# A 128-step software pipeline: written out step by step, or two register loops over most of its steps

## The chip, the cores and the metric

The kernel runs on one NeuronCore of a Trainium2 chip. The metric is the device time of one execution in microseconds (us). The kernel before was run three times: 3349.0, 3356.7 and 3358.81 us, median 3356.7 us. One of these executions was recorded by the hardware profiler; every row below is from it.

The engines have these names: PE is TensorE's matmuls, PEld its weight loads, DVE is VectorE, ACT is ScalarE, POOL is GpSimd and SP is SyncE, which here only issues DMAs. Each engine takes its instructions from a program of its own, in order, and the engines meet only through semaphores.

## The reference

Four layers in a row over 16 sequences of 512 tokens with 128 features: a differential attention, a grouped attention with a mixture of experts, a stack of eight linear-attention blocks, and a ternary feed-forward layer. The change lies in the third. Its reference, cut to what matters:

```python
x = x + _L1_attn_ref(_layernorm(x), ...)
...
for i in range(8):                                   # NUM_BLOCKS
    residual = x
    Q = fmap(x @ Wq[i] + bq[i]); K = fmap(x @ Wk[i] + bk[i])     # fmap(t) = elu(t) + 1
    value = x @ Wv[i] + bv[i]
    KV = sum over the sequence of K * value;  Ksum = sum over the sequence of K
    V = Q * KV / (Q * Ksum + 1e-6)
    x = _ln(gelu(V @ Wo[i] + bo[i]) + residual, ln1_s[i], ln1_b[i])
    residual = x
    x = _ln(gelu(gelu(x @ W1[i] + b1[i]) @ W2[i] + b2[i]) + residual, ln2_s[i], ln2_b[i])
```

## The kernel before, in words

The function `linear_blocks` does all eight blocks for all 16 sequences. One item of work is one block of one sequence (512 tokens by 128 features); item number i is block i // 16 of sequence i % 16, so there are NG = 128 items. The state of a sequence stays in SBUF (`XC`), features on the partitions.

The items run through a pipeline of six stages. Step g does stage 0 of item g, stage 1 of item g - 1, and so on to stage 5 of item g - 5. Each of PE, ACT, POOL and DVE has a function `part(g, old, on)` with its own share of a step, and `steps(eng, part, ternary)` (L2528) calls it for g = 0 to 132. Nothing reorders this: the order in which Python calls the engines' methods is the order in the program, and waits are written by hand.

What one step holds on each engine, with the names that the rows use:

- PE: projections K, Q and V of item g (L2547 to L2549, three matmuls each, from the split operands `lb_xs` and `lb_wqkv`); the turn back of the first layer norm, `turn_z1` (L2581); the last matmul of `down` of the step before (L2630); `attention_out` (L2589); `up_high` (L2615, L2616) and `up_low` (L2621) into `lb_H`, four times; `turn_z2` (L2602), `turn_y2` (L2574) and `turn_y1` (L2595); three matmuls of `down`.
- DVE: centre the first layer norm (`lb_z1`, L2866), the attention's product (`lb_att`, L2883), `lb_x1` (L2891), centre the second (`lb_z2`, L2866), the elu pieces (L2901 to L2911), the statistics of both norms (L2858, L2861), and `lb_fq` (L2919).
- ACT: logarithm and two exponentials, a table load, `lb_ao` (L2729), the new state `XC` (L2735), four pieces of `lb_h` (L2742) and `lb_ff` (L2753).
- POOL: split the state (L2787, L2790) and `lb_x1` (L2797, L2800) into a high and a low part, the two residual sums (`lb_y1` L2813, `lb_y2` L2824), and two reciprocal roots (L2777, L2779).

PSUM bank `lb_M1` is shared in turn by `turn_z1`, `attention_out` and `turn_y1` and their readers, `lb_M2` by `turn_z2` and `turn_y2`. So `turn_y2` waits until ACT has read `turn_z2` (semaphore x_ready), and `attention_out` until DVE has read `turn_z1` (x1_ready).

The helpers take i as a Python integer or as a register. The parity of a buffer, the block number for a parameter column and the semaphore's value all come from it:

```python
def block_of(i):
    return i // NB if isinstance(i, int) else i >> SHIFT
def state(i):
    b = i % NB if isinstance(i, int) else i & (NB - 1)
```

Of the kernel before, what the change touches and what calls it, by code (L numbers as in the profile page):

```python
# [2398 lines left out]
def linear_blocks(nc, C, R, XC, NBLK, NB):  # L2399
# [3 lines left out]
    NG = NBLK * NB  # L2403
# [4 lines left out]
    with ExitStack() as ctx:  # L2408
# [119 lines left out]
        def steps(eng, part, ternary):  # L2528


            def fixed(g):
                part(g, g + 1 >= NB, lambda k: 0 <= g - k < NG)
            for g in range(NG):
                fixed(g)
            for g in range(NG, NG + 5):
                fixed(g)
                ternary(g - NG)
# [5 lines left out]
        def pe_program(pe):  # L2543
# [120 lines left out]
            def ternary(k):  # L2664
# [20 lines left out]
                if k == 3:  # L2685
# [4 lines left out]
                    last.then_inc(wfcT_filled, 1)  # L2690

            steps(pe, part, ternary)

        def act_program(act):
# [64 lines left out]
            def ternary(k):  # L2759
# [7 lines left out]
                if k == 3:  # L2767
                    act.wait_ge(wfcT_filled, 1)
                    act.activation(W["wfcT"][:, :, :], Q[:, :].rearrange("p (k n) -> p k n", k=KC),
                                   ACT.Copy)  # L2770

            steps(act, part, ternary)

        def pool_program(pool):
# [57 lines left out]
            def ternary(k):  # L2832
# [11 lines left out]
                if k == 1:  # L2844
# [6 lines left out]
                    pool.tensor_scalar(ti, ti, W["scl"][:, 4:5], None, ALU.mult).then_inc(wpr_ready, 1)  # L2851

            steps(pool, part, ternary)

        def dve_program(v):
# [291 lines left out]
```

## Time and profile before

| what | us |
|---|---|
| median of the three runs | 3356.7 |
| the profiled execution | 3349.0 |
| its span, first to last instruction | 3347.3 |
| first matmul of step 0 to first matmul of step 127 of the pipeline | 1707.9 to 3135.0 |
| PE, DVE, ACT, POOL busy, share of the span | 90%, 76%, 67%, 62% |

The profiled execution's own time lies 1.7 us above its span. The pipeline of `linear_blocks` takes a little over two fifths of it. Busy time is the union of the instructions of an engine; register, branch, semaphore and wait instructions leave no rows and count as idle.

### The profile page before, as it was taken

What the parts mean: (1) busy time and instruction counts of PE and PEld (TensorE: products, weight loads), DVE (VectorE), ACT (ScalarE), POOL (GpSimd) and SP (SyncE); (2) the same over time, 40 slices, a digit from 0 to 9 for tenths busy, and PEclk for the clock granted to TensorE, in tenths of its full rate; (3) what the DMA queues carried; (4) which work ended last, traced back from release to release, by engine and by line L of the source; (5) the groups of instructions that cost most, each with busy time, mean ns of one, the idle gap of its engine ahead of it and who ended that gap; (6) DMA issues with size and microseconds to landing.
All of it is one profiled execution on the core that took longest, in us unless ns stands there. A gap on an engine that the chain in (4) does not pass through costs nothing. (4 is left out here: it accounts for less than half of the span.)

```text
span 3347.3 us, 68031 instructions
## 1 busy us (share of the span) xinstructions
PE 3008.8 (90%) x23510; PEld 1845.0 (55%) x23510; DVE 2537.3 (76%) x6953; ACT 2255.3 (67%) x3096; POOL 2059.3 (62%) x2319
## 2 busy tenths in 40 slices
PE   5999996799999987599369999999999999999879
PEld 2555553355555554356236666666666666666556
DVE  4666663888888883344569999999999999999754
ACT  4777773365556556233468888888888888888723
POOL 3444443245455543466658888887887878888733
PEclk8999997699999999799679999999999999999989
DMA  4444444222322220575310000000000000000001
GB/s 104 115 102 115 120 100 85 56 59 66 68 60 51 66 69 20 144 251 158 113 36 1 16 1 16 1 6 10 6 11 1 16 1 16 1 16 1 1 16 36
DMA packets 178773, 178.26 MB, mean 53 GB/s; under 512 B 18660, under 2 KB 159167, under 8 KB 178334
## 3 DMA queue, kind: packets, MB, share of 16 engines
q1 hardware_dynamic: 169342, 157.03, 18.7%
q0 software_dynamic: 9088, 16.88, 1.5%
q8 instruction: 189, 3.10, 0.4%
q14 instruction: 154, 1.26, 0.1%
HBM read 99.74 MB, written 75.86 MB: 52 GB/s over the span
## 5 line engine op out<-in xcount | busy, mean ns | idle before, releaser
L547 ACT ACTIVATE ga_PT<-ga_S 128x1024 f32<-128x1024 f32 (+1 forms) x384 | 336.4, 880 | 261.5 <-PE ga_S L374 261.2
L2630 PE MATMUL lb_FF<-lb_h,lb_w 128*128 128x512 f32 x1024 | 480.9, 592 | 0.0
L2742 ACT ACTIVATE lb_h<-lb_H,lb_prm 128x512 f32<-128x512 f32 x512 | 337.7, 685 | 46.3 <-PE lb_H L2621 44.1
L2866 DVE TENSOR_SCALAR lb_z<-lb_M,lb_mv,lb_rstd 128x128 f32<-128x128 f32 x1024 | 345.1, 399 | 4.3 <-POOL lb_rstd L2779 3.8
L2779 POOL TENSOR_TENSOR lb_rstd<-lb_rstd,half 128x4 f32<-128x4 f32 x256 | 260.8, 1019 | 36.9 <-issue 0.9
L2630 PEld LDWEIGHTS lb_FF<-lb_h,lb_w 128*128 128x128 f32 x1024 | 193.4, 189 | 145.3 <-issue 91.9
L2615 PE MATMUL lb_H<-lb_x1s,lb_w 128*128 128x512 f32 x512 | 264.6, 517 | 5.1 <-issue 5.1
L1522 POOL TENSOR_SCALAR_AFFINE_SELECT da_PT<-da_PT 128x1024 f32<-128x1024 f32 x128 | 145.8, 1144 | 197.3 <-ACT da_PT L1452 197.3
L2858 DVE BATCH_NORM_STATS2 lb_stats<-lb_M 128x6 f32<-128x128 f32 x1024 | 225.7, 281 | 24.9 <-PE lb_M L2574 13.6
L1457 ACT ACTIVATE da_PT<-da_SY 128x1536 f32<-128x1536 f32 x128 | 185.2, 1447 | 70.2 <-PE da_SY L1327 69.0
L1951 POOL DMA_INDIRECT moe_ys<-moe_y,moe_dest x156 | 153.6, 984 | 103.6 <-DVE moe_y L1921 63.2
L2621 PE MATMUL lb_H<-lb_x1s,lb_w 128*128 128x512 f32 x512 | 214.3, 419 | 2.2 <-POOL lb_x1s L2800 2.1
L2813 POOL TENSOR_TENSOR lb_y<-lb_ao,XC 128x512 f32<-128x512 f32 x128 | 192.7, 1506 | 37.8 <-ACT lb_ao L2729 37.4
L2616 PE MATMUL lb_H<-lb_x1s,lb_w 128*128 128x512 f32 x512 | 202.8, 396 | 0.0
L409 PE MATMUL ga_O<-ga_PT,ga_V 128*32 128x128 f32 (+2 forms) x3584 | 200.8, 338 | 0.0
L1339 PE MATMUL da_O<-da_PT,da_V 128*32 128x128 f32 (+2 forms) x3584 | 191.7, 326 | 3.8 <-ACT da_PT L1457 2.3
L374 PE MATMUL ga_S<-ga_qT,ga_kT 51*128 51x128 bf16 (+2 forms) x1792 | 141.2, 251 | 43.4 <-DVE ga_bm L765 29.4
L2790 POOL TENSOR_TENSOR lb_xs<-XC,lb_xs 128x512 fp32r<-128x512 f32 x128 | 165.5, 1293 | 20.9 <-issue 20.6
L2800 POOL TENSOR_TENSOR lb_x1s<-lb_x,lb_x1s 128x512 fp32r<-128x512 f32 x128 | 165.0, 1289 | 21.3 <-issue 21.3
L672 POOL DMA_INDIRECT moe_xs<-ga_rows,slot x128 | 128.1, 1001 | 73.7 <-issue 41.9
L765 DVE TENSOR_REDUCE ga_bm<-ga_S 128x8 f32<-128x1024 f32 x128 | 156.1, 1220 | 19.3 <-PE ga_S L398 18.2
L2723 ACT ACT_TABLE_LOAD x130 | 166.8, 1283 | 2.3
(352 smaller groups left out, 8336.1 us busy)
## 6 DMA issues: line engine op xcount, KB each, us to landing
moe_w<-experts_dram SPq DMA_DIRECT2D x39, 384.0 KB, 3.3
da_qT<-da_stq SPq DMA_DIRECT2D x64, 192.0 KB, 4.2
da_kT<-da_stk SPq DMA_DIRECT2D x64, 192.0 KB, 5.0
ga_qT<-ga_stq SPq DMA_DIRECT2D x32, 384.0 KB, 6.3
moe_x<-moe_xs SPq DMA_DIRECT2D x39, 258.0 KB, 4.0
tc_g<-moe_ys SPq DMA_DIRECT2D x32, 256.0 KB, 3.3
lb_split<-moe_parts SPq DMA_DIRECT2D x8, 896.0 KB, 5.7
da_stq<-da_parts SPq DMA_DIRECT2D x16, 384.0 KB, 2.4
```

Source lines behind the costliest of these rows:

```text
L409: last = pe.matmul(O[32 * c:32 * c + 32, q0:q0 + cols], V[:, (n // 4) % BUF, j, n % 4, :], PT[:, (2 * n + c // 2) % RING, c % 2, o:o + col ...
L547: act.activation(PT[:, n % RING, :, lo:hi], score_banks(u)[:, :, 0:hi - lo], ACT.Exp, scale=SCALE).then_inc(probs, 1)
L1339: last = pe.matmul(O[32 * c:32 * c + 32, q0:q0 + cols], V[:, (n // 4) % 2, j, 2 * (n % 4) + c % 2, :], PT[:, (2 * n + c // 2) % RING, c % ...
L2615: pe.matmul(H[:, k % 2, :], w1[:, 0, k, :], x1s[:, 0, :], start=True, stop=False)
L2616: pe.matmul(H[:, k % 2, :], w1[:, 1, k, :], x1s[:, 0, :], start=False, stop=False)
L2621: pe.matmul(H[:, k % 2, :], w1[:, 0, k, :], x1s[:, 1, :], start=False, stop=True).then_inc(h_filled, 1)
L2630: pe.matmul(FF[:, :], w2[:, k, :], h[:, k, :], start=(k == 0), stop=(k == KC - 1)).then_inc(ff_filled, 1)
L2742: act.activation(h[:, k, :], H[:, k % 2, :], ACT.Gelu_apprx_tanh, bias=col(FB1 + k, i)).then_inc(h_ready, 1)
L2779: pool.tensor_tensor(out[:, :], out[:, :], C["half"][:, 0:NT], ALU.pow).then_inc(done, 1)
L2813: pool.tensor_tensor(y1[:, :], ao[:, :], state(i), ALU.add).then_inc(y1_ready, 1)
L2858: v.bn_stats(stats[:, t, :], M[:, t * P:(t + 1) * P])
L2866: last = v.tensor_scalar(z[:, t, :], M[:, t * P:(t + 1) * P], mv[:, t, 0:1], rstd[:, t:t + 1], ALU.subtract, ALU.mult)
```

## The change

`steps` keeps steps 0 to 4, 15, 127 and 128 to 132 written out. Steps 5 to 14 become one loop whose counter g is a register of each engine, and steps 16 to 126 a second one: 10 and 111 passes. 121 of the 133 steps then run from a loop body.

```diff
             def fixed(g):
                 part(g, g + 1 >= NB, lambda k: 0 <= g - k < NG)
-            for g in range(NG):
+            for g in range(5):
                 fixed(g)
+            with eng.Fori(5, NB - 1) as g:
+                part(g, False, lambda k: True)
+            fixed(NB - 1)
+            with eng.Fori(NB, NG - 1) as g:
+                part(g, True, lambda k: True)
+            fixed(NG - 1)
             for g in range(NG, NG + 5):
                 fixed(g)
                 ternary(g - NG)
```

The work and its order are the same on every engine. What is new are instructions that compute on registers. In the built program a REGISTER_ALU is one such operation (a semaphore's value, a parity); an ISA row in a loop body is a group of up to four of them fused into one instruction (an address from g: shift, times four, plus base); COMPARE_AND_BRANCH closes a pass. The lines of the changed kernel stand 6 higher than those of before.

VectorE, one step of before, from `lb_z1` on (M1 and M2 are the two banks):

```order
L2866 TENSOR_SCALAR lb_z1<-lb_M1,lb_mv1,lb_rstd1 128x128 x4
L2883 SCALAR_TENSOR_TENSOR lb_att<-lb_fq,lb_kvsum,lb_rt 128x512
L2891 TENSOR_SCALAR lb_x1<-lb_M1,lb_prm 128x512
L2866 TENSOR_SCALAR lb_z2<-lb_M2,lb_mv2,lb_rstd2 128x128 x4
L2901 TENSOR_SCALAR lb_ek<-lb_ek 128x512
```

The same place in the second loop, from the head of the body:

```order
L2538 ISA
L2881 REGISTER_ALU
L2872 TENSOR_SCALAR lb_z1<-lb_M1,lb_mv1,lb_rstd1 128x128 x4
L2889 SCALAR_TENSOR_TENSOR lb_att<-lb_fq,lb_kvsum,lb_rt 128x512
L2896 REGISTER_ALU
L2897 REGISTER_ALU
L2897 ISA x2
L2897 TENSOR_SCALAR lb_x1<-lb_M1,lb_prm 128x512
L2901 REGISTER_ALU
L2903 REGISTER_ALU
L2872 TENSOR_SCALAR lb_z2<-lb_M2,lb_mv2,lb_rstd2 128x128 x4
```

Four register instructions now stand right ahead of `lb_x1`; in the built program the first of them (L2896) carries the wait for `turn_z1`, which before was held by `lb_x1` itself. In the rest of the body one ISA stands ahead of each of L2911, L2917 and L2925, and a REGISTER_ALU and the branch at the end: 14 register instructions and branches in all.

ScalarE around the state `XC`, before:

```order
L2723 ACT_TABLE_LOAD
L2729 ACTIVATE lb_ao<-lb_M1,lb_prm 128x512
L2735 ACTIVATE XC<-lb_M2,lb_prm 128x512
L2742 ACTIVATE lb_h<-lb_H,lb_prm 128x512 x2
```

and in the second loop:

```order
L2729 ACT_TABLE_LOAD
L2735 ISA
L2735 ACTIVATE lb_ao<-lb_M1,lb_prm 128x512
L2740 REGISTER_ALU
L2741 ISA x2
L2741 REGISTER_ALU
L2741 ISA
L2741 ACTIVATE XC<-lb_M2,lb_prm 128x512
L2745 ISA
L2747 REGISTER_ALU
L2748 ISA
L2748 ACTIVATE lb_h<-lb_H,lb_prm 128x512
```

Of the five ahead of `XC` the second (the first of the two ISA) carries the wait for `turn_z2`; it and the three behind it come after that wait. 25 register instructions and branches are in ACT's body.

GpSimd around the split of `lb_x1`, before:

```order
L2787 CAST lb_xs<-XC 128x512
L2797 CAST lb_x1s<-lb_x1 128x512
L2800 TENSOR_TENSOR lb_x1s<-lb_x1,lb_x1s 128x512
L2813 TENSOR_TENSOR lb_y1<-lb_ao,XC 128x512
```

and in the second loop:

```order
L2793 COPY lb_xs<-XC 128x512
L2800 REGISTER_ALU
L2802 ISA
L2803 REGISTER_ALU
L2803 ISA
L2803 COPY lb_x1s<-lb_x1 128x512
L2806 TENSOR_TENSOR lb_x1s<-lb_x1,lb_x1s 128x512
L2819 REGISTER_ALU
L2819 ISA
L2819 TENSOR_TENSOR lb_y1<-lb_ao,XC 128x512
```

Here L2802 carries the wait for `lb_x1`, and the REGISTER_ALU of L2819 the one for `lb_ao`. POOL's body has 18 register instructions and branches, PE's has 16, none of them between the three matmuls of one product but for one ISA inside K's.

## Rows read from the trace of the kernel before

**Rows 1.** The page: engines' busy time, and tenths of 40 slices of the span.
```profile
PE 3008.8 (90%) x23510; PEld 1845.0 (55%) x23510; DVE 2537.3 (76%) x6953; ACT 2255.3 (67%) x3096; POOL 2059.3 (62%) x2319
PE   5999996799999987599369999999999999999879
PEclk8999997699999999799679999999999999999989
```

**Rows 2.** K's first matmul, all 128 steps: ns min/median/max, first and last start.
```profile
L2547 PE MATMUL lb_K<-lb_xs,lb_wqkv x128: 471/802/802, 1707.9 to 3135.0; 128*128 128x512 f32 x128
```

**Rows 3.** Busy time by engine (instructions) from 1785.6 to 3135 us; then PEclk, DMA share, GB/s.
```profile
1785.60:3135.00 1349.40, 1343.54 (x5623) 879.75 (x5621) 1277.49 (x4070) 1165.40 (x1555) 1083.72 (x1196) 1.00 0.03 7
```

**Rows 4.** Waits from 2000 to 3100 us: us in total, times, longest.
```profile
ACT lb_ao L2729 <- PE lb_M L2589: 84.8, 98, 1.7
POOL lb_rstd L2777 <- DVE lb_mv L2861: 84.0, 98, 2.3
...
POOL lb_x1s L2797 <- DVE lb_x L2891: 48.7, 97, 0.5
PEld lb_M L2589 <- issue: 46.6, 194, 0.3
PEld lb_M L2574 <- issue: 41.5, 96, 0.4
...
ACT XC L2735 <- PE lb_M L2602: 20.7, 98, 0.2
...
DVE lb_att L2883 <- ACT lb_rt L2707: 6.2, 37, 0.4
...
DVE lb_mv L2861 <- issue: 1.6, 6, 0.4
DVE lb_fq L2919 <- issue: 0.7, 2, 0.4
```

**Rows 5.** DVE's timeline, parts of one step: start, length, line, operands, idle before.
```profile
2807.72 1.34 DVE L2866 TENSOR_SCALAR lb_z<-lb_M,lb_mv,lb_rstd 128x128 f32<-128x128 f32 x4
2809.20 0.75 DVE L2883 SCALAR_TENSOR_TENSOR lb_att<-lb_fq,lb_kvsum,lb_rt 128x512 f32<-128x512 f32 x1
2810.07 0.81 DVE L2891 TENSOR_SCALAR lb_x<-lb_M,lb_prm 128x512 f32<-128x512 f32 x1
...
2814.04 0.75 DVE L2905 SCALAR_TENSOR_TENSOR lb_fk<-lb_K,lb_prm,lb_ek 128x512 f32<-128x512 f32 x1 [0.43 <-issue]
...
2818.78 0.38 DVE L2861 BATCH_NORM_AGGREGATE lb_mv<-lb_stats 128x2 f32<-128x6 f32 x4
```

**Rows 6.** Timeline of all engines in one step, the chain through x1 and XC.
```profile
2402.72 0.60 PE L2581 MATMUL lb_M<-ident,lb_z 128*128 128x128 f32 x4
2403.36 0.81 DVE L2891 TENSOR_SCALAR lb_x<-lb_M,lb_prm 128x512 f32<-128x512 f32 x1
2404.23 0.61 POOL L2797 CAST lb_x1s<-lb_x 128x512 fp32r<-128x512 f32 x1 [0.52 <-DVE lb_x L2891]
2405.01 1.28 POOL L2800 TENSOR_TENSOR lb_x1s<-lb_x,lb_x1s 128x512 fp32r<-128x512 f32 x1 [0.16 <-issue]
2405.17 0.80 PE L2615 MATMUL lb_H<-lb_x1s,lb_w 128*128 128x512 f32 x1
2406.03 0.60 PE L2602 MATMUL lb_M<-ident,lb_z 128*128 128x128 f32 x4
2406.36 0.19 PEld L2621 LDWEIGHTS lb_H<-lb_x1s,lb_w 128*128 128x128 f32 x1
2406.67 0.78 ACT L2735 ACTIVATE XC<-lb_M,lb_prm 128x512 f32<-128x512 f32 x1 [0.21 <-PE lb_M L2602]
2407.57 0.42 PEld L2574 LDWEIGHTS lb_M<-ident,lb_y 128*128 128x128 f32 x4 [0.43 <-issue]
```

**Rows 7.** SP's DMA issues at the start of the expert stage: start, length.
```profile
1377.73 0.39 SPq L1961 DMA_DIRECT2D moe_x<-moe_xs  x1
1378.87 0.34 SPq L1965 DMA_DIRECT2D moe_w<-experts_dram  x1
1379.25 0.43 SPq L1972 DMA_DIRECT2D moe_raw<-bqkv_dram  x1
```

**Rows 8.** Instruction fetches (packets, MB, share of 16 engines), 2000 to 3100 us.
```profile
q8 instruction: 38, 0.62, 0.2%
q14 instruction: 65, 0.53, 0.2%
```

**Rows 9.** The smallest store from 1180 to 1200 us: KB, us from issue to landing.
```profile
ga_stk<-ga_partsK SPq DMA_DIRECT2D x1, 32.0 KB, 1.6
```

## The prediction

> **What bounds the kernel now.** I read the page first, then only the stage that the change touches. The page has PE busy nine tenths of the span [rows 1], but that is a mean over five stages; the change lies in one of them. K's first matmul occurs once a step, so its first and last start give the step: (3135.0 - 1707.9) / 127 = 11.24 us [rows 2]. In the steady part, 1349.4 us or 120 steps, PE is busy 1343.5 us (99.6%), DVE 1277.5 (94.7%), ACT 1165.4 (86%) and POOL 1083.7 (80%), at the full granted clock of 1.00 [rows 3]. So per step PE is idle 0.05 us, DVE 0.60, ACT 1.5 and POOL 2.2 us.
>
> The waits say which of these idle times is slack. ACT's sits almost wholly ahead of `lb_ao` (84.8 us over 98 steps), POOL's ahead of the roots and of the split of x1: these two wait for others. DVE hardly waits for anybody: 6.2 us for ACT in 1100 us [rows 4]. Its 0.60 us is instead in gaps of about 0.1 us: one behind each of the four drains in a step, one ahead of `lb_att`, one ahead of `lb_x1` (2809.20 + 0.75 = 2809.95, `lb_x1` starts 2810.07) [rows 5]. The reader is to see two bounds that lie within 0.1 us of each other: PE, which streams without a gap, and DVE, which has work at every moment and pays only for the hand-over from one instruction to the next.
>
> The third thing to see is how tight the links between them are [rows 6]. `turn_z1` ends at 2402.72 + 0.60 = 2403.32 and `lb_x1` starts at 2403.36. `lb_x1` ends 2404.17, POOL starts at 2404.23; its high half ends 2404.84 and PE takes it at 2405.17 (0.33 us to spare), its low half ends 2406.29 and PE loads for it at 2406.36 (0.07 to spare). `turn_z2` ends 2406.63, ACT starts `XC` at 2406.67 and ends 2407.45, PE starts `turn_y2` at 2407.57, and here the weight load has already been idle 0.43 us, 96 times in the stretch [rows 4]. Every handover takes 0.04 to 0.12 us. Nothing in the stage can absorb a later handover on these two paths beyond the 0.33 and 0.07 us.
>
> **The change part by part.** It removes no engine work and moves none. What it removes: some 90% of the stage's code, so most of the instruction fetches, 38 + 65 packets in 1100 us [rows 8]. DVE's odd gaps of 0.4 us (as the 0.43 us "issue" ahead of L2905 [rows 5]) come 1.6 us in six and 0.7 us in two in 1100 us [rows 4]; if they are fetches, all of them going is worth about 2.3 us per 1100, so 3 us over 121 steps. I book -3.
>
> What it adds: per step 14 register instructions and branches on DVE, 16 on PE, 25 on ACT, 18 on POOL, 121 times. Their unit price u does not show directly, since they leave no rows. It is bounded by SP. Between two DMA issues of the expert stage stand a load of a register and three ISA of the register kind: 1377.73 + 0.39 = 1378.12 to 1378.87 is 0.75 us. Between two issues with nothing between them 1379.21 to 1379.25 is 0.04 us [rows 7]. So u is at most 0.25 us (the load free), 0.19 with equal shares, and at least 0.04. A plain REGISTER_ALU does one operation where an ISA does up to four, and the load goes to memory, so both push u below 0.19. I take u = 0.11 as a mean over both kinds, near the middle of 0.04 and 0.19; both stay in the range.
>
> Most of the added instructions cost nothing: one that stands ahead of its engine's next instruction while the engine still works on the last is covered. Those that matter stand behind a wait or a drain, because then the engine is empty.
>
> On DVE: ahead of `lb_x1` four, all behind the wait for `turn_z1`, where DVE has nothing left to do (+4u). Ahead of L2905 and of L2919 one each, behind a drain (+2u). Ahead of L2911 one, covered by L2908 (0.42 us). Ahead of `lb_z2` and `lb_ek` three, covered by `lb_x1` and `lb_z2`. At the end of the pass an add, the branch, an ISA and an add, of which the four L2861 (0.38 us [rows 5], but dispatched one by one behind the last drain) cover some 0.2 us: +4u - 0.2. Sum 10u - 0.2 = 0.90 us per step. It adds in full, as DVE has no wait to give up.
>
> On PE's path: `lb_x1` later by 4u, POOL's split by 3u more (L2802 to L2803, behind the wait), so the high half arrives 7u - 0.33 = 0.44 us late. `turn_z2` stands behind it in PE's queue and moves by the same. ACT then has four of its five register instructions behind the wait for `turn_z2`, so `turn_y2` comes at 11u - 0.33 = 0.88 us late. The low half, 7u - 0.07 = 0.70, and `lb_y1` (3u behind `attention_out`, in its own chain) stay under that. All that PE has queued behind `turn_y2` moves with it: `turn_y1`, two products of `lb_H`, `down` and the next step's K. PE's own 16 stand ahead of matmuls of which several hundred ns are still streaming; I cost them at nothing, and at 2u if the ones at the head of K are exposed.
>
> The two paths run beside each other and share the `lb_x1` piece, so they do not add; the longer sets the step: 0.90 us, so 12.14 us a step. ACT's 1.5 us and POOL's 2.2 us of slack shrink (ACT adds 25u = 2.75 us, most of it beside running instructions) and are late third and fourth, not first.
>
> Sum: 121 x 0.90 = 109 us, less 3, is 106. The profiled execution took 3349.0 (span 3347.3 and 1.7 around it), so 3455. The median of the runs shown is 7.7 us above that execution; by it I say 3462. With u = 0.04: DVE 0.20, times 121 = 24, less 3: 3378. With u = 0.19: 11u - 0.33 = 1.76, times 121 = 213, less 3: 3567. With u = 0.25: 2.42, 293, so 3647.
>
> The Trainium skill bears on the branch: its page "Advanced Engine Details and Errata", section "Control Flow Timing", has about 108 ns for a compare-and-branch. That agrees with the u taken here; no row of this trace shows a branch of this kind.
>
> **The rivals.** *A pass that has to be fetched again.* The rows show code that arrives in packets of 16 KB (0.62 MB / 38) and 8 KB (0.53 MB / 65) [rows 8]. If a jump back finds its target gone, its engine stands still until it is there. The smallest store took 1.6 us to land [rows 9]; I take that for one fetch. Only engines whose body lies across a boundary of such packets would pay, each pass; DVE and PE in full, 1.6 x 121 = 194 us on top of the 3462, so 3656; ACT would pay it less its 1.5 us of slack. For it: nothing in this trace, since it jumps back nowhere. Against it: 18065 recorded instructions in 1349.4 us [rows 3] are 14,700 in 1100 us, so 1.15 MB are at most 78 bytes each, and a packet holds 105 (8 KB) or 210 (16 KB) of them or more. The bodies of ACT, POOL and DVE, 34 to 52 instructions, are short against that, PE's with its weight loads is some 110; so a body may well lie in one packet, and two neighbouring packets may both stay. The page "Runtime: NRT & Kernel Launch" of the Trainium skill, section "Instruction fetch mechanics", states the rule behind this rival: a taken branch out of a window of two pages forces a fetch and stalls the engine. By it only a body that leaves this window pays.
>
> *The queue hides it all: not slower.* The register instructions run in the sequencer while the engine works. If they are taken ahead of the waits, so that the values are ready when the semaphore comes, each of the four places above costs one hand-over as now, and the fetch gaps go: 3356.7 - 3 = 3354. The place that decides is `lb_x1`: DVE's sequencer must get past L2896, which carries the wait. It can't, since the wait is on the first of the four, and 0.08 us a step is all that this case can lose (10 us of 121 steps). For it: u so small that only the back edge shows.
>
> *The register instructions cost more than u = 0.19,* because an ISA with a shift and a parity is slower on DVE or POOL than on SP; u = 0.25 is 3647 as above. Its mark would be all four engines idle more and the instruction packets gone.
>
> **How the numbers follow.** The forecast case, u between 0.04 and 0.19, 3378 to 3567: 72%. Fetched again, 3560 to 3700: 13%. Dearer instructions: 6%. Hidden: 7% within 0.3% and 2% faster. About 0.3% (10 us) is what a measurement of this kernel can tell from no change. So faster 2% plus 1% for what I don't see, 0.03; same 0.07; slower 0.90. The forecast is 3462. The range leaves out the hidden case and half of the two dear ones: 3380 to 3640.
>
> **What would show each step.** K's first matmul should step by 12.1 us instead of 11.24. PE busy in the stage should fall to 92 to 93% of it, at a clock that stays 1.00 (in the slices where PE is now busy 7 or 8 tenths, the clock is still 9 or more in most [rows 1]). The idle time ahead of `lb_x1` should grow from 0.12 to some 0.5 us, that ahead of POOL's L2803 by 0.3 more and that from `turn_z2`'s end to `XC` from 0.04 to 0.5 us; behind DVE's drains 0.1 each. Instruction packets in the stage should nearly vanish; if they rise, the first rival holds. The stages before and behind should keep their times. Wrong would be the forecast if the step stays at 11.3, or if the longest new gap is at the branch.

## The result and the profile after

The changed kernel takes 3511.0 us (median of four runs, 3508.5 to 3519.1) against 3352.9 us for the kernel before (four runs, 3344.9 to 3358.8): 1.0478 times as long, 95% interval [1.0447, 1.0508], or 158 us more. The forecast was 3462, with a range of 3380 to 3640. The sign, the stage and most of the places were as told, but a part of the loss has a cause that the prediction did not name, and the nearness of the number is partly luck. A second measurement of the same kernel gave 3514.4 us, ratio 1.0474 [1.0454, 1.0495].

The page of the changed kernel (busy time by engine, PE's tenths, its granted clock, the instruction queues over the whole span, which in the kernel before held 189 and 154 packets), then K's first matmul in all 128 steps, first in this profile and then in the one of the second measurement:

```profile
PE 3071.2 (87%) x23510; PEld 1832.8 (52%) x23510; DVE 2447.4 (69%) x6953; ACT 2272.9 (64%) x3096; POOL 2163.5 (61%) x2319
PE   6999995888888884987289999999999999999878
PEclk9999995899999996999599999999999999999989
q8 instruction: 143, 2.34, 0.3%
q14 instruction: 76, 0.62, 0.1%
```

```profile
L2553 PE MATMUL lb_K<-lb_xs,lb_wqkv x128: 470/802/802, 1765.5 to 3329.2; 128*128 x121, 128*128 128x512 f32 x7
```

```profile
L2553 PE MATMUL lb_K<-lb_xs,lb_wqkv x128: 475/797/802, 1713.6 to 3319.3; 128*128 x121, 128*128 128x512 f32 x7
```

The step was 11.24 us [rows 2]. It is (3329.2 - 1765.5) / 127 = 12.31 us in the first profile and (3319.3 - 1713.6) / 127 = 12.64 in the second. The first profiled execution reached the stage 57.6 us later than the kernel before; the second, of the same file, 5.7 us later. So most of the late start belongs to that one execution (it took 3541.9 us, 31 above the median), not to the change. That the step itself differs between two executions of one file is part of the puzzle below.

Busy time by engine in the steady part, 120 steps, as in [rows 3] (then the granted clock, DMA share, GB/s):

```profile
1843.00:3329.20 1486.20, 1392.10 (x5635) 865.99 (x5635) 1193.99 (x4077) 1183.23 (x1557) 1189.03 (x1199) 1.00 0.02 6
```

PE is busy 93.7% where it was 99.6%, the clock is 1.00 as before. The surprise stands in the next two figures: DVE has *less* busy time than before, 1194 us for 1277, and POOL *more*, 1189 for 1084. The work of neither has changed. Some operations of DVE have become shorter and some of POOL longer.

The waits from 2100 to 3200 us (us in total, times, longest), where before DVE waited for hardly anybody [rows 4]:

```profile
DVE lb_stats L2864 <- PE lb_M L2601: 107.0, 87, 1.2
POOL lb_x1s L2803 <- DVE lb_x L2897: 99.6, 89, 1.2
PEld lb_H L2627 <- POOL lb_x1s L2806: 90.1, 89, 1.0
...
ACT XC L2741 <- PE lb_M L2608: 62.5, 89, 0.7
...
DVE lb_x L2897 <- PE lb_M L2587: 32.6, 71, 0.6
...
DVE lb_z L2872 <- issue: 16.8, 89, 0.2
```

DVE is no longer a bound: it stands 1.2 us a step ahead of its statistics. PE waits 1.0 us a step for POOL's low half of `lb_x1` (L2806). The chain of the same step in the timeline, with its parts that answer to [rows 6]:

```profile
2412.86 0.63 PE L2587 MATMUL lb_M<-ident,lb_z 128*128 128x128 f32 x4
...
2414.02 0.81 DVE L2897 TENSOR_SCALAR lb_x<-lb_M,lb_prm 128x512 f32 x1 [0.46 <-PE lb_M L2587]
...
2415.15 0.61 POOL L2803 CAST lb_x1s<-lb_x 128x512 fp32r x1 [1.12 <-DVE lb_x L2897]
2415.94 1.96 POOL L2806 TENSOR_TENSOR lb_x1s<-lb_x,lb_x1s 128x512 fp32r<-128x512 f32 x1 [0.17 <-issue]
...
2416.02 0.42 DVE L2907 TENSOR_SCALAR lb_ek<-lb_ek 128x512 f32<-128x512 f32 x1
...
2416.35 0.42 DVE L2909 TENSOR_SCALAR lb_eq<-lb_eq 128x512 f32<-128x512 f32 x1
...
2416.57 0.60 PE L2608 MATMUL lb_M<-ident,lb_z 128*128 128x128 f32 x4
...
2417.59 0.78 ACT L2741 ACTIVATE XC<-lb_M,lb_prm 128x512 f32 x1 [0.70 <-PE lb_M L2608]
...
2417.95 0.19 PEld L2627 LDWEIGHTS lb_H<-lb_x1s,lb_w 128*128 128x128 f32 x1 [1.02 <-POOL lb_x1s L2806]
```

From the end of `turn_z1` to the load for `up_low` (PEld L2627 above) it was 2406.36 - 2403.32 = 3.04 us [rows 6]; it is 2417.95 - 2413.49 = 4.46. The 1.42 us more are three pieces: `lb_x1` starts 0.53 behind `turn_z1` instead of 0.04 (+0.49, four register instructions), POOL's cast starts 0.32 behind `lb_x1` instead of 0.06 (+0.26, three), and the low half takes 1.96 us instead of 1.28 (+0.68). The first two are the price that the prediction put on the path. The third is a tensor operation on the same data that has become half as long again. Here are both sides of it in the kernel before (timeline of DVE and POOL, the step of [rows 6]):

```profile
2405.36 1.21 DVE L2901 TENSOR_SCALAR lb_ek<-lb_ek 128x512 f32<-128x512 f32 x1
2406.49 0.41 DVE L2903 TENSOR_SCALAR lb_eq<-lb_eq 128x512 f32<-128x512 f32 x1
2406.54 1.52 POOL L2813 TENSOR_TENSOR lb_y<-lb_ao,XC 128x512 f32<-128x512 f32 x1 [0.25 <-ACT lb_ao L2729]
```

There the first min (`lb_ek`, the elementwise minimum inside elu) takes 1.21 us and the second (`lb_eq`), of the same shape and kind, 0.41; in the changed kernel both take 0.42. The first of them starts while POOL's low half runs, in both kernels: 0.35 us behind its start before, 0.08 behind it now. So the rows suggest that DVE and POOL get in each other's way, and that who pays has changed. That was the question for the runs.

### The profile page after: what moved, and what is told of

The parts are those of the page before. It is cut to its first block and busy times, and to the rows that moved or that the text cites. A ratio compares the mean times of both kernels' runs of the same rounds, so it can differ in the third digit from the quotient of the medians.

```text
span 3540.1 us, 76026 instructions
## 1 busy us (share of the span) xinstructions
PE 3071.2 (87%) x23510; PEld 1832.8 (52%) x23510; DVE 2447.4 (69%) x6953; ACT 2272.9 (64%) x3096; POOL 2163.5 (61%) x2319
## 5 line engine op out<-in xcount | busy, mean ns | idle before, releaser
L2627 PE MATMUL lb_H<-lb_x1s,lb_w 128*128 128x512 f32 x512 | 215.8, 421 | 93.9 <-POOL lb_x1s L2806 93.6
L2806 POOL TENSOR_TENSOR lb_x1s<-lb_x,lb_x1s 128x512 fp32r<-128x512 f32 x128 | 244.9, 1913 | 22.1 <-issue 22.1
L2621 PE MATMUL lb_H<-lb_x1s,lb_w 128*128 128x512 f32 x512 | 228.6, 446 | 5.1 <-issue 5.1
L2622 PE MATMUL lb_H<-lb_x1s,lb_w 128*128 128x512 f32 x512 | 203.1, 397 | 0.0
L2819 POOL TENSOR_TENSOR lb_y<-lb_ao,XC 128x512 f32<-128x512 f32 x128 | 187.6, 1465 | 8.0 <-ACT lb_ao L2735 7.8
L2796 POOL TENSOR_TENSOR lb_xs<-XC,lb_xs (+1 forms) x128 | 164.8, 1287 | 31.4 <-issue 31.1
L2735 ACT ACTIVATE lb_ao<-lb_M,lb_prm 128x512 f32<-128x512 f32 x128 | 88.2, 689 | 127.1 <-PE lb_M L2595 127.0
L2627 PEld LDWEIGHTS lb_H<-lb_x1s,lb_w 128*128 128x128 f32 x512 | 96.3, 188 | 141.8 <-POOL lb_x1s L2806 123.9
```

The lines of the kernel that those rows point to most:

```text
L2621: pe.matmul(H[:, k % 2, :], w1[:, 0, k, :], x1s[:, 0, :], start=True, stop=False)
L2622: pe.matmul(H[:, k % 2, :], w1[:, 1, k, :], x1s[:, 0, :], start=False, stop=False)
L2627: pe.matmul(H[:, k % 2, :], w1[:, 0, k, :], x1s[:, 1, :], start=False, stop=True).then_inc(h_filled, 1)
L2806: pool.tensor_tensor(x1s[:, 1, :], x1_of(i), x1s[:, 0, :].bitcast(F32), ALU.subtract).then_inc(x1_low_ready, 1)
```

## The experiments

**Which engine's loop costs.** `steps` gets an argument; where it is True the engine runs the two loops, otherwise the unrolled code. One engine alone is looped in each of four kernels. The edit at the call, in `loop_dve` for VectorE:

```diff
-            steps(v, part, ternary)
+            steps(v, part, ternary, True)
```

> Only VectorE's 121 steps are looped; the other engines are written out as before. Theory A (the step is set by the chain turn_z1, lb_x1, POOL's high and low half of x1, up_low; what DVE adds there is one handover of 0.5 us instead of 0.04): L2806 stays at 1.29 us, lb_ek stays at 1.2 us, the step goes from 11.24 to 11.5 to 11.7 us, the time is 30 to 60 us above before. Theory B (DVE itself is the bound, as the prediction had it, 10 register instructions in the open): 12.1 us a step, 100 us above before.

> Only GpSimd's 121 steps are looped. Theory A: POOL's three register instructions behind lb_x1 delay the low half of x1 by 0.3 us, and with that its start falls together with DVE's lb_ek, DVE goes first, and the low half takes 1.95 instead of 1.29 us: 0.8 to 0.95 us a step, 95 to 115 us above before, with lb_ek at 0.42 us. Theory B (cost is register instructions alone, the longer half is a coincidence): 0.25 us a step, 30 us above before.

> Only ScalarE's 121 steps are looped. Theory A: XC starts 0.4 us later behind turn_z2 and turn_y2 waits for it; 0.2 to 0.4 us a step, 25 to 50 us above before; the low half of x1 stays at 1.29 us. Theory B (ACT's slack of 1.5 us hides it): within 10 us of before.

> Only TensorE's 121 steps are looped. Theory A: PE's register instructions and its branch lie beside matmuls that still stream: within 12 us of before (0.1 us a step). Rival C (the back edge or PE's register instructions stand open, some 0.3 us a pass or more): 36 us above before or more, with K's first weight load idle ahead.

| looped | time, us | ratio [95%] | step, us |
|---|---|---|---|
| PE alone | 3354.1 | 0.9990 [0.9979, 1.0002] | 11.24 |
| ACT alone | 3379.1 | 1.0076 [1.0051, 1.0102] | 11.48 |
| POOL alone | 3440.6 | 1.0246 [1.0217, 1.0274] | 11.87 |
| DVE alone | 3566.7 | 1.0629 [1.0599, 1.0660] | 12.86 |

(The step is K's first start to its last, divided by 127. Every ratio here and below is against the kernel before, measured again beside the run: medians from 3350.8 to 3357.7 us.) PE's sixteen instructions a step cost nothing that this measurement can tell. ACT's cost 23 us, a little under the 25 to 50 of theory A, and mostly through the new state: `XC` starts 0.46 us behind `turn_z2`, and PE, which waited there in no step before, waits 0.41 us a step for it. The waits of that kernel from 2100 to 3100 us:

```profile
ACT XC L2745 <- PE lb_M L2612: 39.4, 86, 0.5
...
PE lb_M L2584 <- ACT XC L2745: 34.5, 84, 0.4
```

POOL's cost 85 us, 10 under the range of theory A, with the durations that it named. DVE's loop alone is *dearer than all four together*, 211 us, which no sum of register instructions gives: both theories were far too low. The rows in which it meets POOL (timeline):

```profile
2405.62 1.28 POOL L2810 TENSOR_TENSOR lb_x1s<-lb_x,lb_x1s 128x512 fp32r<-128x512 f32 x1 [0.16 <-issue]
2405.98 1.21 DVE L2911 TENSOR_SCALAR lb_ek<-lb_ek 128x512 f32<-128x512 f32 x1
...
2406.86 1.48 POOL L2823 TENSOR_TENSOR lb_y<-lb_ao,XC 128x512 f32<-128x512 f32 x1
...
2407.11 1.51 DVE L2913 TENSOR_SCALAR lb_eq<-lb_eq 128x512 f32<-128x512 f32 x1
```

The first min is blocked as before, and now the second too: 1.51 for 0.41. POOL's sum `lb_y1` no longer waits for `lb_ao` and starts 0.25 us ahead of the second min; in the kernel before it started 0.05 behind it. The step grew by 13.01 - 11.27 = 1.74 us in the steady part, of which 1.10 is this min; the 0.64 left is DVE's register work. By the medians of its timeline, the gaps ahead of `lb_x1`, of the operations behind two drains and of `lb_z1` have grown by 0.46, 0.13, 0.10 and 0.27, together 0.96; the gap ahead of `lb_att`, 0.15 before, is gone (0.23 back, as that operation now starts before the last ends), and 0.09 more comes back elsewhere.

**The same kernel again,** for a second profile beside these:

> The changed kernel once more. The step should be 12.31 us again (K's first to last start 1563.7 us). Its first profile lay 31 us above its median and had the pipeline begin 58 us later than before. If the stages ahead of the pipeline are really slower with this program, K's first start is 20 to 30 us above before's 1707.9 in this profile too; if that was one odd execution, it is within 10 us, and then the median of 3511 leaves some 20 us that the step does not explain.

3514.4 us, ratio 1.0474 [1.0454, 1.0495]. K's first start was at 1713.6, as it should be if the late start was one odd execution; but the step was 12.64 us and not 12.31 again. Two steps of its timeline, next to each other:

```profile
2609.99 1.28 POOL L2806 TENSOR_TENSOR lb_x1s<-lb_x,lb_x1s 128x512 fp32r<-128x512 f32 x1 [0.17 <-issue]
2610.08 1.48 DVE L2907 TENSOR_SCALAR lb_ek<-lb_ek 128x512 f32<-128x512 f32 x1
2611.23 1.47 POOL L2819 TENSOR_TENSOR lb_y<-lb_ao,XC 128x512 f32<-128x512 f32 x1
...
2611.48 1.51 DVE L2909 TENSOR_SCALAR lb_eq<-lb_eq 128x512 f32<-128x512 f32 x1
...
2623.35 1.97 POOL L2806 TENSOR_TENSOR lb_x1s<-lb_x,lb_x1s 128x512 fp32r<-128x512 f32 x1 [0.17 <-issue]
2623.43 0.41 DVE L2907 TENSOR_SCALAR lb_ek<-lb_ek 128x512 f32<-128x512 f32 x1
2623.76 0.42 DVE L2909 TENSOR_SCALAR lb_eq<-lb_eq 128x512 f32<-128x512 f32 x1
```

In both steps the min starts 0.08 to 0.09 us behind the low half. In the first step DVE loses both meetings, that of the first min with the low half and that of the second min with `lb_y1`. In the second POOL loses: its low half stands until both mins, which follow each other, are done, and `lb_y1` comes after them. Every step of the pipeline, read in this way (left out are the steps of the fill and a few single ones, most of them written out). Counts of steps, with medians in us; "ahead" is how far POOL's operation starts before DVE's (minus: behind it):

| kernel | steps | step length | low half ahead of first min | low half / first min | `lb_y1` ahead of second min | second min |
|---|---|---|---|---|---|---|
| before | 120 | 11.27 | 0.35 | 1.28 / 1.21 | -0.05 | 0.41 |
| ACT looped | 121 | 11.53 | 0.35 | 1.27 / 1.21 | -0.19 | 0.41 |
| POOL looped | 109 | 11.88 | 0.08 | 1.97 / 0.42 | no meeting | 0.42 |
| same kernel | 12 | 12.49 | 0.08 | 1.28 / 1.48 | 0.07 | 1.52 |
| DVE looped | 119 | 13.01 | 0.35 | 1.28 / 1.21 | 0.25 | 1.51 |
| changed, first profile | 119 | 12.39 | 0.08 | 1.96 / 0.42 | no meeting | 0.42 |
| same profile | 2 | 13.43 | 0.09 | 1.29 / 1.48 | 0.25 | 1.51 |
| changed, second profile | 75 | 12.39 | 0.08 | 1.96 / 0.42 | no meeting | 0.42 |
| same profile | 46 | 13.36 | 0.08 | 1.28 / 1.48 | 0.25 | 1.51 |

A step of the changed kernel is 12.39 us where POOL loses and 13.4 where DVE loses twice. The two profiles differ by 44 steps of the dear kind, 44 x 0.97 = 43 us; their stages differ by 1605.7 - 1563.7 = 42.0. So the two stage lengths are explained. The order changes from step to step, but it is no even coin: of the 46 dear steps of the second profile 6 lie in the first half of the 128 and 40 in the second, and the first profile has 2 in all. What tips it is open. By an estimate from these two kinds of step, an execution at the median has some 20 dear ones (158 - 121 x 1.12 = 22 us, over 0.97); none such was profiled.

**A delay without a loop.** The kernel before, unrolled, with three plain register instructions on GpSimd behind the wait for `lb_x1`, where the loop has three (and one wait more, on `xs_ready`):

```diff
                 pool.wait_ge(x1_ready, i + 1)
+                pool.reg_add(spare, spare, 1)
                 if reused(i):
                     pool.wait_ge(h_filled, KC * i)
+                pool.reg_alu(spare, spare, 63, ALU.bitwise_and)
+                pool.wait_ge(xs_ready, i + 1)
+                pool.reg_alu(spare, spare, 1, ALU.bitwise_or)
                 pool.tensor_copy(x1s
```

> The kernel before, written out, with three plain REGISTER_ALU on GpSimd between the wait for lb_x1 and the cast of its high half, and no loop. Theory A (a delay there is what turns the order of POOL's low half and DVE's lb_ek): the delay is 0.15 to 0.25 us, the low half goes from 1.29 to 1.95 us and lb_ek from 1.19 to 0.43; 0.6 to 0.7 us a step more, 75 to 90 us above before, as loop_pool's 85. Theory B (the loop itself, its branch or its register addresses, does it): at most 0.2 us a step, 25 us, with the low half at 1.29 us. A plain add may be so short (under 0.05 us) that the order does not turn; then the handover shows it.

3488.9 us, ratio 1.0401 [1.0379, 1.0423], 136 us for 0.25 us a step of delay on one engine (the cast starts 0.31 behind `lb_x1` for 0.06, so 0.08 an instruction). Both theories missed: the loss is larger than either said, and the order that turned is not the one that theory A named. The first min starts 0.11 behind the low half and is blocked as before; it is the second meeting that has turned. In 112 steps DVE loses twice (1.45 and 1.51), at 12.36 us a step; in 11 POOL loses. No loop, no branch and no address in a register is needed for it; a quarter of a microsecond on POOL is enough, and it costs four times itself (12.36 - 11.27 = 1.09).

The rows of the kernel before say what the second meeting hangs on. A blocked first min lets the second start 0.20 us behind the end of the low half (2406.49 against 2406.29). `lb_y1` stands right behind the low half on POOL, and there it still waited for `lb_ao`, to 2406.54: 0.05 too late to get in ahead. Where the low half comes later, or `lb_ao` earlier, `lb_y1` no longer waits and gets in first.

**The addresses worked out early.** In the changed kernel, the register work for an address or a count is issued ahead of the wait instead of behind it, on DVE for `lb_x1` and for the three columns of the elu pieces, and on POOL for `lb_x1` and the state:

```diff
+        def ahead(eng, *what):
+            for a in what:
+                value = getattr(a, "offset", a)
+                if not isinstance(value, int):
+                    eng.lower_val(value)
...
+                ahead(pool, x1_of(i), state(i + 1), i + 1, KC * i)
                 pool.wait_ge(x1_ready, i + 1)
...
                     centre(M1, mv1, rstd1, z1, z1_ready)
+                    ahead(v, x1_of(i), col(S1, i), col(B1, i), i - 1)
...
+                    ahead(v, col(BK1, g), col(BV, g), col(BQ1, g))
                     v.drain()
```

> The changed kernel with the parities and most address arithmetic of lb_x1 and of POOL's split and sum computed ahead of the waits: one ISA instead of four instructions stays behind the wait for turn_z1, one instead of three behind the wait for lb_x1. Theory A (what counts is where the register instructions stand): turn_z1's end to lb_x1 falls from 0.53 to 0.2 us, lb_x1's end to the cast from 0.32 to 0.15, the order of low half and lb_ek turns back (1.29 and 1.2 us); then DVE pays and bounds, with its open gaps of 0.6: 11.7 to 12.1 us a step, 30 to 80 us under the changed kernel. Theory B (their number counts): no change against the changed kernel's 3511.

3402.8 us, ratio 1.0148 [1.0129, 1.0167]: 108 of the 158 us come back, more than the 30 to 80 of theory A. The step is 11.65 in 121 steps, all of one kind: first min 1.31 at 0.25 behind the low half, low half 1.28, second min 0.41 at the same moment as `lb_y1`. The edit moves register work and turns the order at the port together, so it does not say how much of the 108 us is which.

**The low half first, by a wait.** The changed kernel with DVE's first min held until POOL's low half is done:

```diff
                 if on(0):
+                    if on(2):
+                        v.wait_ge(x1_low_ready, g - 1)
                     v.wait_ge(ek_ready, g + 1)
```

> The changed kernel with one more wait on VectorE: lb_ek starts only when POOL has written the low half of x1. Theory A: the low half takes 1.29 instead of 1.95 us and PE's wait for it goes, but DVE stands still 1.3 us for it, which uses up its 1.2 us of waiting ahead of the statistics: DVE then bounds, 12.2 to 12.5 us a step, within 20 us of the changed kernel. Rival (only the chain through the low half counts): 11.7 us a step, 75 us faster than the changed kernel.

3617.2 us, ratio 1.0794 [1.0773, 1.0816], step 13.40. It missed. The low half is 1.28 again, as meant, but DVE pays 1.2 us for the wait and the first min is blocked all the same (1.40), now by `lb_y1`. Waiting for one of two POOL operations that stand back to back frees nothing.

**Three more:** a drain ahead of the first min, to end the tie; the early addresses on POOL alone; and the early addresses on ACT and for the state's low half as well.

```diff
# ek_later, on the changed kernel
                 if on(0):
+                    if on(5):
+                        v.drain()
                     v.wait_ge(ek_ready, g + 1)
# early_pool, on the changed kernel
+                ahead(pool, x1_of(i), state(i + 1), i + 1, KC * i)
                 pool.wait_ge(x1_ready, i + 1)
# early_all, on early_regs
+                    ahead(act, col(BO, i))
+                    if on(5):
+                        ahead(act, state(g - 5), col(S2, g - 5), col(B2, g - 5), g - 4)
                     act.wait_ge(o_filled, i + 1)
...
+                    ahead(act, state(i), col(S2, i), col(B2, i), i + 1)
                     act.wait_ge(z2_turned, i + 1)
...
+                    ahead(pool, state(g + 1), part_of_x(g + 1, 1), part_of_x(g + 1, 0))
                     pool.drain()
```

> The changed kernel with one drain more on VectorE, right ahead of the first min (ek), nothing else. In the changed kernel that min starts 0.07 to 0.09 us after GpSimd's low half of x1, and either side wins: where GpSimd pays (low half 1.96, both mins 0.42) the step is 12.39, where VectorE pays twice (mins 1.48 and 1.51, low half 1.28) it is 13.35, and after the single step in which the min started 0.35 late (mins 1.20 and 0.41, low half 1.28) it was 12.04. Theory A (the order at the port decides, and a start 0.2 us later is no tie any more): the min starts 0.2 to 0.35 after the low half, low half 1.28 and mins 1.3 and 0.42 in nearly every step, step 12.1 to 12.25 (12.04 and up to 0.2 for the drain on VectorE, the bound), time 3475 to 3500, faster than the changed kernel although it does one thing more. Theory B (POOL loses to VectorE in a looped kernel wherever they meet, the drain only adds): low half stays 1.96 in most steps, time 3511 to 3535.

> The changed kernel with the addresses and counts of x1 and of the state worked out on GpSimd ahead of its wait for x1, all else as changed. Theory A (the 0.26 us of register work behind that wait cost little as such, but turn the order at the port): the cast starts 0.06 to 0.1 after x1, the first min 0.25 to 0.35 after the low half, low half 1.28, mins 1.3 and 0.42, step 12.04 as after the one step in which the changed kernel had that order, so 121 times 0.35 less and the double stalls gone: 3455 to 3475. Theory B (the 0.26 us lie on TensorE's path one for one, and the low half is slow for a reason of its own): low half 1.96 still, 121 times 0.26 less: 3480.

> The kernel in which VectorE and GpSimd already work out their addresses ahead of their waits (11.65 us a step, 3402.8), with ScalarE's for the new state (XC) and the attention output, and GpSimd's for the low half of the state, worked out early as well. Theory A (what is left of the loss is ScalarE's register work between turn_z2 and XC, 0.38 there, TensorE being the bound again at 98.5% busy): wait from turn_z2 to XC falls from 0.46 to 0.1 to 0.2, step 11.35 to 11.45, time 3370 to 3385. Theory B (VectorE is the bound with its drains and back edge): no change, 3395 to 3405.

| kernel | time, us | ratio [95%] | step | low half ahead | low half / first min | `lb_y1` ahead | second min |
|---|---|---|---|---|---|---|---|
| drain | 3603.3 | 1.0748 [1.0724, 1.0773] | 13.35 | 0.33 | 1.28 / 1.23 | 0.25 | 1.51 |
| early on POOL | 3582.8 | 1.0688 [1.0660, 1.0715] | 13.19 | 0.25 | 1.28 / 1.31 | 0.20 | 1.51 |
| early on all | 3545.7 | 1.0581 [1.0552, 1.0610] | 12.87 | 0.25 | 1.28 / 1.31 | 0.04 | 1.54 |

All three times missed, by 100 to 160 us, all upwards, and all in the same way. The first meeting went as theory A said in each: 0.25 or more apart, low half 1.28, first min 1.2 to 1.3, in 121 steps. But theory A had left out the second meeting. With the low half on time and DVE slow, `lb_y1` stands ready right behind it, gets in ahead of the second min, and DVE pays again. Between the third kernel (3545.7) and the one that it was made from (3402.8) stand a few register instructions issued earlier, and 143 us more time; the rows of the second meeting in the slower, then in the faster one:

```profile
2412.13 1.29 POOL L2831 TENSOR_TENSOR lb_y<-lb_ao,XC 128x512 f32<-128x512 f32 x1 [0.15 <-ACT lb_ao L2745]
2412.18 1.52 DVE L2923 TENSOR_SCALAR lb_eq<-lb_eq 128x512 f32<-128x512 f32 x1
```

```profile
2404.60 0.41 DVE L2918 TENSOR_SCALAR lb_eq<-lb_eq 128x512 f32<-128x512 f32 x1
2404.61 1.55 POOL L2827 TENSOR_TENSOR lb_y<-lb_ao,XC 128x512 f32<-128x512 f32 x1 [0.21 <-ACT lb_ao L2742]
```

The two starts differ by 0.05 us one way and by 0.01 the other, in a pair of operations that stood in no sum.

**The second meeting settled by a semaphore.** The third of these kernels, with `lb_y1` held until the second min is done:

```diff
-                    v.tensor_scalar(eq[:, :], eq[:, :], 1.0, -1.0, ALU.min, ALU.add)
+                    v.tensor_scalar(eq[:, :], eq[:, :], 1.0, -1.0, ALU.min, ALU.add
+                                    ).then_inc(eq_min_done, 1)
...
+                    if on(0):
+                        pool.wait_ge(eq_min_done, g + 1)
                     pool.wait_ge(ao_ready, i + 1)
```

> The kernel of the run before in which VectorE, GpSimd and ScalarE work out their addresses ahead of their waits (12.87 us a step, 3545.7), and GpSimd waits for one semaphore more ahead of y1: the end of VectorE's second min (eq). Theory A (a second meeting at the port decides: the second min is free at 0.41 where it starts with or ahead of y1, 0.05 ahead in the kernel before, and blocked at 1.5 where y1 starts 0.04 or more ahead of it, as in all but two steps of that kernel): the second min 0.41, the first still 1.2 to 1.3, low half 1.28, step 11.4 to 11.55, time 3365 to 3390, though it waits for more. Theory B (the second min is slow because of what the early addresses cost VectorE, or GpSimd's later y1 reaches TensorE through turn_y1): step 12.5 or more, time above 3500.

3439.5 us, ratio 1.0250 [1.0233, 1.0267]. One more wait makes the kernel 106 us faster: second min 0.41 in all 123 steps behind the pipeline's fill, step 11.95 for 12.87. That is theory A's mechanism, but not its size; 11.4 to 11.55 was expected. The rest is what theory B had in its second half, a later `lb_y1` that reaches PE:

```profile
POOL lb_y L2834 <- DVE lb_eq L2926: 66.4, 84, 0.8
...
PEld lb_M L2609 <- POOL lb_y L2834: 45.8, 84, 0.6
```

0.55 us a step of PE's weight loads stand at `turn_y1` behind it. `lb_y1` starts 0.59 us behind the second min, as the semaphore fires when that is done; a fence that needed only its start was not tried. No version with all four engines looped beat the kernel before; the nearest was 3402.8.

## Why the prediction came out as it did

*What bounds the kernel.* PE as the bound of the kernel before held, and its own register instructions are free when it is looped alone (ratio 0.9990). DVE as a second bound held for DVE's loop alone, but in the changed kernel DVE stands 1.2 us a step idle. The prediction read DVE's 94.7% as work. About 0.8 us of each step's "work" was the first min standing blocked (1.21 for 0.42), and that can move to another engine.

*The price of a register instruction* was right. u was taken as 0.11, near the middle of a range of 0.04 to 0.19 [rows 7]; measured are (0.53 - 0.04) / 4 = 0.12 on DVE, (0.32 - 0.06) / 3 = 0.09 on POOL, (0.42 - 0.04) / 4 = 0.10 on ACT, 0.08 for a plain addition. The instructions do leave rows once they are there. Of `lb_x1` in the changed kernel, from 2100 to 3100 us (ns min/median/max, first and last start):

```profile
L2897 DVEq FUSED_REGOPS  x162: 81/108/136, 2103.9 to 3096.5; - x162
L2897 DVEq ALU_OP  x81: 45/45/45, 2103.8 to 3096.3; - x81
```

*Where they count.* These marks came nearly as told: idle time ahead of `lb_x1` 0.12 to 0.46 us (0.5 told), ahead of L2803 0.26 more (0.3 told), `turn_z2` to `XC` 0.04 to 0.42 (0.5 told), behind DVE's drains 0.08 to 0.21 and 0.09 to 0.19, and 0.27 more at the back edge, the jump to the head of the body (4u - 0.2 = 0.24 told). PE fell to 93.7% (92 to 93 told) at an unchanged clock. On DVE they sum to the 0.96 us found in its loop alone, where 10u - 0.2 = 0.90 was told; but "It adds in full, as DVE has no wait to give up" did not hold, as 0.64 of the 0.96 reached the step.

*The step that failed* is the low half on PE's path: "The low half, 7u - 0.07 = 0.70 [...] stay under that." The delay in front of it was right, 0.49 + 0.26 = 0.75. Its length was taken as fixed. It went from 1.28 to 1.96, so PE's load for it comes 1.42 us late, not 0.70, and it, not `turn_y2`, is the place where PE waits; `turn_y2` loads right behind `up_low` and waits for nothing. The rest of the round gives 0.3 back, and the step is 12.39 us in place of 12.14, 1.12 above the 11.27 of before. The steps in which DVE loses twice add 0.97 each: 2 of them in one profile, 46 in the other. That DVE's own path would be the longer one failed with it, as DVE got 0.8 us back from its mins. The 158 us do not split into register work and contention: of the 1.42 us on the path about 0.75 is delay by registers and 0.68 the blocked low half, but the first is what brings about the second. So part of the nearness of 3462 is luck. Its 0.90 us a step came from a path that did not set the step and that would have cost 0.64, and the contention, at nothing in its sum, made up for that and more. The single-engine runs, from 0 to 211 us, show how little of it is a sum.

*The fetches.* Booked at -3; the runs do not separate them from the rest. From 2000 to 3100 us the changed kernel has one DMA queue and no instruction packet, where there were 103 [rows 8]:

```profile
q1 hardware_dynamic: 6080, 6.23, 1.9%
```

So the first rival, a pass fetched again at 194 us, is refuted: in the whole of the pipeline, 121 jumps back on each of four engines, six packets arrive, four of them ahead of 1850 us. The Trainium skill's "Runtime: NRT & Kernel Launch", section "Instruction fetch mechanics", agrees with this for bodies that stay in its window; whether a longer one pays was not tried. *The queue hides it all* is refuted as such, but half right as a remedy: when the values are worked out ahead of the waits, 108 of 158 us return. *Dearer instructions than 0.19* is refuted by the 0.08 to 0.12 above.

*The contention.* These runs show that where POOL's sum or difference (two inputs in SBUF) meets DVE's min, the one that gets in second stands until the other is done. A min that starts 0.35 behind the low half ends 0.28 us behind its end (2405.36 + 1.21 = 2406.57, against 2406.29), and so it is wherever a min is blocked in the filled pipeline: in all fourteen profiles it ends 0.27 to 0.30 us behind the end of a POOL operation, whenever it started. A blocked low half or `lb_y1` ends 1.11 to 1.17 us behind the end of the DVE operation that it met (the mins, or the addition L2908 to `lb_eq`). Both are some 0.15 us less than the operation takes when it is free. The pair has more meetings than two. POOL's cast of the state (L2793, 0.61 us when free) ends 0.47 us behind the end of DVE's `lb_att`, which reads two tensors, in nearly every step; its mean is 0.75 us before and 1.04 in the changed kernel, 0.29 of the 0.88 us a step by which POOL's busy time grew. No run shows what that costs.

The Trainium skill's page "SBUF — State Buffer", section "Who interferes with whom", has the rule: DVE in a mode that uses two ports and GpSimd take a shared pair of ports as a whole, whoever issues first, and the other blocks entirely. The trace agrees on the whole-instruction blocking, by the ends just named; that the min is in such a mode no row shows. On "first" the records differ from it within a margin. At the first meeting, POOL won wherever its record starts 0.10 us or more ahead. DVE won at 0.07 and less, though from 0.03 to 0.07 POOL's record starts first. At 0.08 and 0.09 either did (DVE in 280 steps of all profiles, POOL in 60). At the second, `lb_y1` won from 0.02 ahead on and DVE up to 0.01. So the start in a record is not the moment at which the pair is taken, and at 0.08 to 0.09 us the profile cannot tell who will pay. Why the margin differs between the two meetings is open.

Open, too, is how much of the remaining 50 us of the 3402.8 kernel is register work: its PE is busy 98.5% from 2100 to 3100 us, and ACT's `XC` still stands 0.46 behind `turn_z2` there. The one run meant to remove that lost the second meeting instead.

## What to carry to other kernels

Here a register loop's bookkeeping was free in front of an engine that is busy and cost about 0.1 us an instruction behind a wait or a drain; count only those on the chain, and try working addresses out ahead of the wait. Before pricing any delay on DVE or POOL, look for two operations of one kind and shape with different durations on one of them (1.21 and 0.41 here): in this kernel it was a lock that the other engine held, the order at it was set by a few hundredths of a microsecond, and a delay of 0.25 us cost 1.1. In a stage with such a pair, a trial of one edit tells nothing on its mechanism until the durations at the meetings have been read, since earlier addresses can make it slower (3402.8 to 3545.7) and one more wait faster (3545.7 to 3439.5).

## What the runs showed that was not expected

- A loop on one engine can cost more than the same loop on all four: DVE alone 3566.7 us, all four 3511.0.
- Two orders live in one program and change from step to step at the same recorded gap of 0.08 us: 12.39 and 13.36 us a step, 75 and 46 times in one execution.
- Register instructions behind a wait take about 0.12 us each on DVE, 0.09 on POOL and 0.10 on ACT; PE's sixteen a step cost nothing behind its streaming matmuls.
- The back edge of a body leaves DVE idle 0.19 us, and from 2000 to 3100 us, some 90 of them on each engine, no instruction was fetched.
- Every blocked min ends 0.27 to 0.30 us behind the end of a POOL operation, in all profiles.
